# Key products by 64-token chunks in one round, inverses in four parts, first filter inputs loaded in the projection

**Profiler page.** How to read it: one execution, slowest core, us unless ns; L and a number is a source line. 1 busy time by engine, 2 the same in 40 slices (tenths; PEclk the granted TensorE clock), 3 DMA queues, 4 the chain that set the end, 5 groups by cost and what they waited for, 6 DMA issues and landing times.

```text
span 2323.8 us, 41398 instructions
## 1 busy us (share of the span) xinstructions
PE 2086.2 (90%) x16936; PEld 1766.6 (76%) x16936; DVE 1157.7 (50%) x1819; ACT 864.5 (37%) x1406; POOL 533.1 (23%) x563
## 2 busy tenths in 40 slices
PE   7888873776899888779999999999999999999998
PEld 5776763676777777658888888888888888888886
DVE  5777768963477767732343244234324323432332
ACT  4445541110233333234344344434434433443442
POOL 1112787875455554500000000000000000000000
PEclk9999996798799999989999999999999999999999
DMA  5766666776999999500000000000000000000000
GB/s 162 203 189 178 185 206 173 245 248 235 217 226 207 208 206 204 132 27 1 19 19 1 19 19 1 19 19 19 1 19 19 1 19 19 19 1 19 19 1 18
DMA packets 247007, 217.02 MB, mean 93 GB/s; under 512 B 159042, under 2 KB 210754, under 8 KB 242242
## 3 DMA queue, kind: packets, MB, share of 16 engines
q1 hardware_dynamic: 234562, 184.30, 31.0%
q10 hardware_dynamic: 12288, 30.41, 4.5%
HBM read 130.52 MB, written 84.15 MB: 92 GB/s over the span
## 4 chain that ended last, share of the span: by engine, by line
PE 55%; issue 1%; DVE 1%; ACT 1%; DMA 0%; POOL 0%; DVEq 0%; SPq 0%; ACTq 0%; POOLq 0%
PE B L1573 49%; PE O L1600 5%; PE T L1531 1%; DVE yb L1706 0%; ACT gate L1645 0%; DMA x<-x_s 0%; DVE stats L1737 0%; ACT L1645 0%; DVE z L1732 0%; DVE z L1728 0%; DVE xl L1686 0%; DVE z L1751 0%; ACT xh L1633 0%; POOL rstd L1787 0%; DVEq L1701 0%
## 5 line engine op out<-in xcount | busy, mean ns | idle before, releaser
L1573 PE MATMUL B<-act1l,wr 128*128 128x512 f32 x1024 | 398.5, 389 | 0.0
L1573 PE MATMUL B<-act0h,wr 128*128 128x512 f32 x1024 | 398.3, 389 | 0.0
L1573 PE MATMUL B<-act0l,wr 128*128 128x512 f32 x1024 | 398.3, 389 | 0.0
L1573 PE MATMUL B<-act1h,wr 128*128 128x512 f32 x1024 | 398.3, 389 | 0.0
L1659 ACT ACTIVATE yb<-B,scol 128x512 f32<-128x512 f32 x256 | 176.2, 688 | 581.1 <-PE B L1573 581.1
L1694 DVE TENSOR_TENSOR act0l<-yb,act0h 128x512 fp32r<-128x512 f32 x256 | 176.1, 688 | 378.0 <-ACT act0h L1662 375.8
L1784 POOL TENSOR_TENSOR rstd<-mv,ln_eps 128x4 f32<-128x4 f32 x16 | 3.2, 199 | 1303.5 <-DVE mv L1745 1303.5
L453 DVE SCALAR_TENSOR_TENSOR acc<-proj,taps,acc 128x512 f32<-128x512 f32 x288 | 214.7, 750 | 84.8 <-ACT acc L399 76.3
L1694 DVE TENSOR_TENSOR act1l<-yb,act1h 128x512 fp32r<-128x512 f32 x128 | 88.7, 693 | 295.4 <-ACT act1h L1662 295.4
L1573 PEld LDWEIGHTS B<-act0h,wr 128*128 128x128 f32 x1024 | 192.3, 188 | 39.9
L1573 PEld LDWEIGHTS B<-act1h,wr 128*128 128x128 f32 x1024 | 192.3, 188 | 39.9
(11 more groups left out here) (169 smaller groups left out, 3213.7 us busy)
## 6 DMA issues: line engine op xcount, KB each, us to landing
qk_s<-yT SPq DMA_DIRECT2D x16, 1024.0 KB, 6.2
kk_s<-kfull SPq DMA_DIRECT2D x16, 1024.0 KB, 6.4
qk<-qk_s SPq DMA_DIRECT2D x32, 512.0 KB, 6.5
wraw<-in_ffn_w ACTq DMA_DIRECT2D x32, 352.0 KB, 6.5
toe<-in_toe_short ACTq DMA_DIRECT2D x32, 320.0 KB, 7.4
xt<-in_xt SPq DMA_DIRECT2D x16, 524.0 KB, 4.3
k_s<-ktok SPq DMA_DIRECT2D x16, 512.0 KB, 7.2
v_s<-vtok SPq DMA_DIRECT2D x16, 512.0 KB, 3.2
```

The lines of the kernel that those rows point to most:

```text
L1573: last = nc.tensor.matmul(B[slot % 4][:, :], w, part, start=(k == 0 and i == 0), stop=(k == kts - 1 and i == len(parts) - 1))
```

**Starting point.**

| | before |
|---|---|
| time, median of 3 | 2330.04 us |
| the profiled execution, its own time | 2325.58 us |
| its span | 2323.8 us |
| TensorE busy | 2086.2 us (90%) |
| VectorE busy | 1157.7 us (50%) |
| ScalarE busy | 864.5 us (37%) |
| GpSimd busy | 533.1 us (23%) |
| DMA | 217.02 MB in 247007 packets |

**Computes.**

```python
CHUNK = 32
q, k, v_direct = (silu(causal_conv4(hidden @ W.T)) for W in (Wq, Wk, Wv))    # 4 heads of 64
beta = sigmoid(hidden @ Wb.T)
q, k = l2norm(q), l2norm(k)
kb = k * beta
A = where(strictly_lower, -(kb @ k.T), 0)       # per chunk of 32 tokens
T = inverse(eye - A)                            # solve_triangular
u, w = T @ (v * beta), T @ kb
for each chunk:                                 # state S per sequence and head
    u_adj = u_i - w_i @ S
    o_i = q_i @ S + where(causal, q_i @ k_i.T, 0) @ u_adj
    S = S + k_i.T @ u_adj
local_s, local_m, local_l = fir3(v_direct), fir15(v_direct), fir63(v_direct)
probs = softmax((hidden @ gate_w + gate_b) / exp(log_temp)) * (1 - 5 * eps) + eps
o = probs . (local_s, local_m, local_l, delta_out, v_direct)
x = layernorm(x + rmsnorm(o) * norm_w @ Wo.T)
x = layernorm(x + ffn(x))
```

**Patch.**

- Key products are made for chunks of 64 tokens instead of 128, all of a step in one round instead of two; two copies of ScalarE instead of four take them out, and the stored matrices have half the size.
- The inverses are made in four parts of two slots. GpSimd makes the first three, from projection step 6 on, and ends the third at the start of weights_fir; VectorE makes the fourth between the weighings, from group 4 on, five operations for four groups.
- Logits, gate weights and scales of the first three quarters of the steps are made in the projection, after steps 4, 8 and 12; weights_fir makes those of the last quarter.
- The windows of head 0 are written in the projection from the turned values, and the first three Toeplitz tiles are loaded there.
- The loops of the projection over steps are unrolled on TensorE, ScalarE and VectorE.

The core of the diff (left out: names that move into `keep`, semaphores, index slices of the parts):

```diff
 SLOTS = GRP * NQ // P
-NSUB = GRP // P
-EARLY_STEPS = STEPS // NSUB
-EARLY_COLS = {10: (1, 5), 11: (5, 9), 12: (9, 12), 13: (12, 15), 14: (15, 18), 15: (18, 21), 16: (21, 25)}
+PARTS = 4
+PART_STEPS = STEPS // PARTS
+PSLOTS = SLOTS // PARTS
+PGRP = GRP // PARTS
+EARLY_COLS = {6: ((0, 1, 8),), 7: ((0, 8, 14),), 8: ((0, 14, 20),), 9: ((0, 20, 28),),
+              10: ((0, 28, 31), (1, 1, 6)), 11: ((1, 6, 12),), 12: ((1, 12, 18),), 13: ((1, 18, 24),),
+              14: ((1, 24, 31), (2, 1, 4)), 15: ((2, 4, 10),), 16: ((2, 10, 25),)}
 EARLY_END = 25
...
 def blocks_in(queue, io, keep, t):
-    first = t * NS % P
+    c = t // PART_STEPS
+    if c >= 2 and t % PART_STEPS == 0:
+        queue.wait_ge(keep["tri_in"][c % 2], c // 2 * 16 * NQ * PART_STEPS)
     for q in range(NQ):
-        queue.dma_start(keep["tri"][first:first + NS, q * NSUB + t // EARLY_STEPS, :, :],
-                        io["kk_s"][q * CH:q * CH + CH, t * NS:t * NS + NS, q * CH:q * CH + CH].rearrange("i n j -> n i j")
-                        ).then_inc(keep["tri_in"][t // EARLY_STEPS], 16)
+        first = q // 2 * PGRP + t * NS % PGRP
+        queue.dma_start(keep["tri"][first:first + NS, c * PSLOTS + q % 2, :, :],
+                        io["kk_s"][q * CH:q * CH + CH, t * NS:t * NS + NS, q % 2 * CH:q % 2 * CH + CH].rearrange("i n j -> n i j")
+                        ).then_inc(keep["tri_in"][c % 2], 16)
...
-                    sp.wait_ge(kk_out, 4 * n)
-                    sp.dma_start(io["kk_s"][:, t * NS:t * NS + NS, :], kfull[p][:, :, :]).then_inc(kk_stored[p], 16)
+                    sp.wait_ge(kk_out, 2 * n)
+                    sp.dma_start(io["kk_s"][:, t * NS:t * NS + NS, :], kfull[p][:, :, :, :, :].rearrange("p e r s j -> p (e r s) j")
...
+                    sp.dma_start(win0[:, NT + t * BATCH:NT + (t + 1) * BATCH, :], vtok[p][:, 0, :, :]).then_inc(v_stored[p], 16)
+                    sp.dma_start(win0[WIN:P, t * BATCH:(t + 1) * BATCH, :], vtok[p][0:WIN, 0, :, :]).then_inc(v_stored[p], 16)
+                    if t + 1 < STEPS:
+                        sp.dma_start(win0[0:WIN, (t + 1) * BATCH:(t + 2) * BATCH, :], vtok[p][WIN:P, 0, :, :]).then_inc(v_stored[p], 16)
...
-                    squared(t, p, 0)
-                def squared(t, p, first):
-                    if first:
-                        pe.wait_ge(kk_out, t * 4 + 2)
-                    for j in range(4):
-                        s = first * 2 + j
+                    for s in range(BH):
                         b, hh = s // KT, s % KT
-                        for par in range(2):
-                            kt = yT[p][64 * par:64 * par + DK, KT + hh, b * P:b * P + P]
-                            last = nc.tensor.matmul(side[par][:, j * P:j * P + P], kt, kt, start=True, stop=True)
-                            if j == 3:
-                                last.then_inc(kk_ready, 1)
+                        for chunk in HALVES:
+                            for par in range(2):
+                                kt = yT[p][64 * par:64 * par + DK, KT + hh, b * P + chunk.start:b * P + chunk.stop]
+                                last = nc.tensor.matmul(side[par][chunk, s * HC:s * HC + HC], kt, kt, start=True, stop=True)
+                    last.then_inc(kk_ready, 1)
                 def small(t, p):
-                    pe.wait_ge(kk_out, t * 4 + 4)
+                    pe.wait_ge(kk_out, t * 2 + 2)
...
+                    c = t // PART_STEPS - 1
+                    if c in range(PARTS - 1) and t % PART_STEPS == 0:
+                        pe.wait_ge(ktok_out, t + 1)
+                        pe.wait_ge(gam0_done, c + 1)
+                        turn_scales(nc, gam_ps, gam0, ident).then_inc(gam0_turned, 1)
...
-                after = {0: keys, 1: lambda t, p: squared(t, p, 2), 2: small, 4: values}
+                after = {0: keys, 2: small, 4: values}
...
+                for t in range(STEPS):
+                    step(t, t % 2, t // 2, t > 0)
...
+                for n in range(NTOE):
+                    toeplitz(act, io, keep, n)
+                act.wait_ge(prm_in, 16)
+                nc.scalar.activation(itemp[:, :], prm[:, NGATE:NGATE + HEADS], ACT.Exp, scale=-1.0).then_inc(itemp_done, 1)
...
-                    squared_out(t, p, 0)
-                def squared_out(t, p, first):
-                    for g in range(first, first + 2):
-                        act.wait_ge(kk_ready, t * 4 + g + 1)
-                        c = g * 4
-                        nc.scalar.activation(kfull[p][:, c:c + 4, :], side[g % 2][:, :].rearrange("p (s n) -> p s n", n=P),
+                    act.wait_ge(kk_ready, t + 1)
+                    for par in range(2):
+                        nc.scalar.activation(kfull[p][:, :, par, :, :], side[par][:, :].rearrange("p (e s j) -> p e s j", s=GK, j=HC),
                                              ACT.Copy).then_inc(kk_out, 1)
...
-                    step(i * 2 + 1, 1, i, True, False)
+                for t in range(1, STEPS):
+                    step(t, t % 2, (t - 1) // 2, True, t < 2)
+                    if t % PART_STEPS == 0:
+                        c = t // PART_STEPS - 1
+                        act.wait_ge(small_out, t + 1)
+                        if c:
+                            act.wait_ge(gam0_done, c)
+                        nc.scalar.activation(ebeta[:, :, :], raw[:, c * NE:c * NE + NE, NGATE:NGATE + HEADS], ACT.Exp,
+                                             scale=-1.0).then_inc(exp0_done, 1)
+                        act.wait_ge(to_exp0, c + 1)
+                        nc.scalar.activation(lg0[:, :, :, :], lg0[:, :, :, :], ACT.Exp).then_inc(exp0_done, 1)
                 keys_out(STEPS - 1, 1, STEPS // 2 - 1)
-                squared_out(STEPS - 1, 1, 2)
...
+                def first_logits(c):
+                    if c == 0:
+                        link(nc.vector.tensor_scalar(eps[:, :], prm[:, NGATE + HEADS:NGATE + 2 * HEADS], 0.0, 0.2, ALU.max, ALU.min))
+                        link(nc.vector.tensor_scalar(slope[:, :], eps[:, :], -5.0, 1.0, ALU.mult, ALU.add))
+                        dve.wait_ge(itemp_done, 1)
+                    dve.wait_ge(small_out, (c + 1) * PART_STEPS + 1)
+                    gate_logits(nc, link, keep, lg0, mx0, rows(c)).then_inc(to_exp0, 1)
+                def first_shares(c):
+                    dve.wait_ge(exp0_done, 2 * c + 2)
+                    link(gate_shares(nc, link, keep, lg0, mx0, rows(c)))
+                def first_scales(c):
+                    dve.wait_ge(kk_summed, (c + 1) * PART_STEPS + 2)
+                    nc.vector.tensor_scalar(ssk0[:, :, :].rearrange("p (t b) h -> p t (b h)", b=BATCH),
+                                            kk[:, c * PART_STEPS:(c + 1) * PART_STEPS, :], L2_EPS, None, ALU.add)
+                    dve.wait_ge(exp0_done, 2 * c + 1)
+                    link(nc.vector.tensor_scalar(ebeta[:, :, :], ebeta[:, :, :], 1.0, None, ALU.add))
+                    link(nc.vector.tensor_tensor(half0[:, :, :], ssk0[:, :, :], ebeta[:, :, :], ALU.mult))
+                    link(nc.vector.reciprocal(half0[:, :, :], half0[:, :, :]))
+                    if c:
+                        dve.wait_ge(gam0_turned, c)
+                    by_matrix(nc, gam0, half0[:, :, :]).then_inc(gam0_done, 1)
...
+                for t in range(1, STEPS):
+                    step(t, t % 2, (t - 1) // 2, True)
+                    if t % PART_STEPS == 0:
+                        first_logits(t // PART_STEPS - 1)
+                        first_scales(t // PART_STEPS - 1)
+                    if t % PART_STEPS == 1 and t > 1:
+                        first_shares(t // PART_STEPS - 1)
...
+                nc.gpsimd.memset(win0[0:WIN, 0:BATCH, :], 0.0)
+                for i in range(NTOE):
...
+                        sub = Substitution(nc.gpsimd, keep, c, keep["outer0"])
                         if first == 1:
-                            pool.wait_ge(gam0_out, 2)
-                            pool.wait_ge(keep["sub_link"], 1)
+                            blocks_there(pool, keep, c)
+                            sub.zero_above().then_inc(keep["sub_link"], 1)
+                            pool.wait_ge(gam0_out, 2 * c + 2)
+                            pool.wait_ge(keep["sub_link"], c * SUB_LINKS + 1)
                             sub.scaled_columns().then_inc(keep["sub_link"], 1)
-                            pool.wait_ge(keep["sub_link"], 2)
+                            pool.wait_ge(keep["sub_link"], c * SUB_LINKS + 2)
                             sub.ones_on_diagonal()
-                        early_columns(nc, pool, sub, keep, first, end)
-def early_columns(nc, pool, sub, keep, first, end):
+                        early_columns(pool, sub, keep, c, first, end)
+                        if end == CH - 1:
...
+def early_columns(pool, sub, keep, c, first, end):
     for j in range(first, end):
-        pool.wait_ge(keep["sub_link"], 2 * j)
```

(131 more changed lines are left out.)

236 lines of the change are left out of this document (83 added, 153 removed).

**Predicted.** GpSimd's tail was to end the projection near 371 us, 12 us later, and transfers to bind the filter loop, ending at 529 instead of 569 us: 40 us saved, from 2330 to 2290 us, range 2262 to 2318.

**After the run.** About level: a run takes 0.43% less time than it did.

The changed kernel took 2315.8 us, the median of 20 runs (2302.53 to 2324.16), against 2324.2 us for the kernel before (20 runs, 2302.48 to 2335.39). The ratio is 0.9957, with a 95% interval of 0.9938 to 0.9976: faster by 0.4%, where 2290 us had been forecast. The profiled execution took 2316.93 us and its span is 2314.9 us (before: 2323.8).

The account below looks back on a forecast made before the run.

Parts of the forecast that it names:

- Net gain about 8 us: Projection: smaller key products save 14 to 20 us, added VectorE work costs an estimated 10 us; about 8 us gained.
- The inserts: Projection, middle of VectorE's stream: three parts of logits, scales and shares, two more pairs of table loads; estimated cost 10 us.
- The shorter key products: Projection: one round of half the size removes most of TensorE's 26.8 us idle ahead of key products, 14 to 20 us.
- GpSimd's tail: Projection's end: 33 us of columns after the last key squares instead of 13.3; stage ends near 371 us, 12 us later.
- From the stage's start to the first weighing: Filter stage: 13 us instead of 36 with windows loaded and a quarter of the logits left; 23 us saved.
- The loop: Filter stage: 145 us instead of 174; VectorE's smaller share of inverses saves some 25 us, then transfers bind at 313 GB/s.
- The other side: Projection: GpSimd delays squares 4 to 5 us a step, over 45 us growth, kernel 2345 us; slower by over 2%: 0.07.

**Why the prediction was too fast.**

**The main cause.** The change gained 49.1 us in the filter stage and lost 42.7 us in the projection: 25.5 us because GpSimd's substitution keeps the stage open after all else is done, 14.5 us because the logits, shares and scales in the middle of VectorE's stream cost more than the shorter key products give (23.4 against 8.9 us), and 2.7 us by a later start. With 14 of GpSimd's last columns left out, the next stage starts 25.3 us earlier and the kernel takes 2288.3 us instead of 2315.8; with logits and shares moved behind the last step the next stage starts 10.0 us earlier and the kernel takes 2303.05 us. The prediction of 2290 us (measured: 2315.8) had the length of the tail and the filter stage about right and the projection wrong. Its range, up to 2318 us, holds the measured time, but only near its edge: the forecast gain was 40 us and the measured one 8.4 (2315.8 against 2324.2 us for the kernel before, measured beside it).

**The step that failed: "Net gain about 8 us" in the projection.** It was a loss of 17.2 us. Two terms of it were mis-sized, and two were missing.

- *The inserts were put at 10 us.* The six steps in which they stand took 23.4 us more than before, and 33.2 us more than six common steps of the changed kernel. VectorE's stream holds 3.7 us of inserts after step 4 and 6.3 and 6.5 us after steps 8 and 12, and 2.6 to 4.3 us a step later: 27.6 us in all, where 10 were forecast. At that place VectorE had only 1.4 us of slack in a common step, so TensorE waited 2.8 to 6.7 us for it each time instead of 1.7, 18.6 us more over the six. The later inserts are longer as GpSimd is then at its columns: an operation on 320 elements with two inputs took 1.29 us instead of 0.49. Operations with one tensor input can be longer too: a scalar addition on 64 elements took 1.09 us instead of 0.18. The Trainium skill (SBUF — State Buffer, Who interferes with whom) states that a VectorE instruction with two inputs in SBUF contends with a GpSimd instruction that reads SBUF, and that a reduction does not on this chip; the traces agree, with 1.82 us against 1.16 for the one kind and 1.15 against 1.15 for the other.
- *TensorE's clock was not in the sum.* After each such wait the block that takes 2.03 us took 2.65 to 3.86 us, 8.7 us more over the six, and the pieces right behind it another 5.2 us more; the granted clock was 0.54 and 0.50 in the first and third of these blocks. The Trainium skill (TensorE: Matmul & The Clock Gate, Part 1) states that the array has two levels, 1.2 and 2.4 GHz, and that activity sets which one it gets; the trace agrees, with 0.50 and 0.54 in these blocks and 1.00 in the same block of a common step. A large case: with only the scales left in the stream a step still took 28.2 us instead of 19.6; 2.3 us of the difference were more idle time (4.0 instead of 1.7) and some 6 us slower work. How long the slow spell lasts was not the same in two executions of the same instructions: the three steps with scales took 76.7 us in one kernel and 81.8 in another with the same projection.
- *The shorter key products were put at 14 to 20 us.* Eight common steps and the work left behind the last step gave 8.9 us, the unrolled loops included. The 26.8 us of waits ahead of the key products, mostly for ScalarE, went away, but 1.7 us of waiting for VectorE came in their place in each common step. The kernel before with the new key products alone took 2322.2 us, the same as the 2322.23 us of the kernel before beside it: in every second step or so TensorE ran slow behind the emptied gap. With the loops unrolled as well it took 2310.11 us (ratio 0.9914), and the filter stage started 6.2 us earlier; unrolling alone gave 1.2 of these. That is as much as the whole change gained (0.9957, the intervals overlap).
- *A late start was not in the sum either.* It is 2.7 us: TensorE waited 13.5 us for its first inputs instead of 9.7. The cause stays open.

**GpSimd's tail** was forecast at 33 us behind the last key squares; it took 32.7 (368.91 to 401.57 us). Of the 25.5 us above, 19.3 are the longer tail (13.3 us before) and 6.2 are columns that stood ahead of the last key squares. The prediction counted it and still had the stage end at 371 us instead of 401.9: 25 us of that are the projection and 6 those columns, which it had left out.

**From the stage's start to the first weighing** it said 23 us saved; 24.1 were.

**The loop** was forecast at 145 us and took 149.7, with 309 GB/s and a DMA share of 1.00 at its densest. Over the whole loop it moved some 41 MB at 276 GB/s, where the forecast had 44 MB at 313. That the transfers bind all of it was not tested: without the tail and with late logits and shares it took 149.5 us too, with the same bytes and the same VectorE work.

**The other side**, that GpSimd holds back the squares and the kernel takes 2345 us, did not come: with GpSimd's columns beside them, steps without inserts took 19.56 us, and when the shares were moved behind the last step the three steps freed of them came back to 19.1 to 19.6.

**What to carry to other kernels.**

Work put into the middle of a pipeline costs at least its own length less the slack at that place, so add that length up from rows (27.6 us here, not 10), with the longer durations beside a busy GpSimd. Where it goes beyond the slack, each insert stalls the chain, and TensorE can pay for the stall a second time, as slow work after it. Put such work where that engine is idle anyway; here VectorE had 31 us behind the last step. When an engine off the critical path gets more work before a stage boundary, count what it has left after everyone else's last instruction; that remainder is the stage. And a wait that is filled with useful work can be worth keeping: taking the work out left the gap, and behind it TensorE ran slow in every second step or so until the loops were unrolled.

**What the runs showed of the hardware.**

- With 1.71 us idle ahead of a block of projection products the block ran at full clock (2.03 us) in every common step; with 2.04 us idle in a similar step it took 3.38 us, and with 1.88 us once 2.03 and once 3.19. After 4.0 us idle TensorE stayed slow for most of a step: 3.86, 1.91, 1.85 and 6.38 us instead of 2.03, 1.12, 1.08 and 3.80. After 3.9 us idle in another step only the block itself was slow (3.69 us).
- VectorE operations on 960 elements with two inputs in SBUF took 1.82 and 1.87 us beside GpSimd's columns and 1.16 without them; a reduction took 1.15 us both times.
- The 32 key products of 64 by 64 tokens took TensorE 1.16 us a step, the 16 products of 128 by 128 tokens 2 x 1.16 us: half the time for half the elements, in twice the instructions.
- At the turn of its two-step loop ScalarE was idle for 0.21 or 0.37 us that it was not with the loops unrolled. With the small key products the steps at that turn took up to 21.6 us, others 19.65; unrolled, all common steps took 19.56.
